# A block of layer norm, convolution and attention on Trainium2: three-tap convolution by pairs of tokens, the last waves grouped

## The chip, the cores and the metric

The kernel runs on the 8 cores of one Trainium2 chip as one program with no exchange between the cores. Each core computes 256 of the 2 x 1024 tokens. The time is device microseconds of the slowest core; lower is better. Engines by the profile's names: PE is TensorE (PEld its weight loads), DVE VectorE, ACT ScalarE, POOL GpSimd, SP the queue that issues most DMAs.

## The reference, cut to what matters

```python
x = L0_attn_inputs                                    # (2, 1024, 512) f32
mod = (silu(c) @ wmod).reshape(2, 6, 1, 512)
sa, ca, ga, sb, cb, gb = (mod[:, i] for i in range(6))
ga, gb = (2 * (g >= 0) - 1) * maximum(abs(g), 0.25) for g in (ga, gb)
h = layernorm(x) * (1 + ca) + sa
# attention: conv over 3 tokens, 512 -> 3 * 128, then 16 heads of 64 in blocks of 128 tokens
q, k, v = split(conv(h, conv_w, 'SAME') + conv_b, 3)
qh, kh, vh = (t @ w + b for t in (q, k, v))
p = softmax(where(causal, qh @ kh.T / 8, -1e9))
x = x + ga * (((p @ vh) @ wo + bo) @ proj_w + proj_b)
# feed forward
h = layernorm(x) * (1 + cb) + sb
x = x + gb * float16(h @ (weight * scales).T)
```

## The kernel before, in words

Everything is f32 except the mask (bf16), the feed-forward weights (f16, then rounded f32) and zeros for keeping TensorE busy. Channels lie on the 128 partitions, so 512 channels are DT = 4 tiles d. A core's 256 tokens (NT) are two blocks of 128, with one halo token at either end. The program is written out by hand, engine by engine: each engine runs its list in order, and semaphores (`wait_ge`, `then_inc`) tie the lists together. All loads go out at the start, in one order, on SP.

Start: VectorE takes layer norm statistics of x, TensorE transposes the normalised x, and VectorE computes `dot(part, d, weights)` (L504): modulation weights times the row of silu(c), which is spread over all partitions in `silu_row` by a copy out of PSUM bank 7 (L353), with the sum accumulated into one column of `modc`. Parts SCALE1 and SHIFT1 are computed as their weights arrive (`modulation1`); `scale1_of` (L515) adds one to the scale. ScalarE's `modulated` (L360) then writes h tile d, and GpSimd's `edges` (L281) zeroes the halo column outside the sequence.

Convolution: `conv_product` (L743) multiplies, for each d, tap t and part m (query, key, value), the weights `cw` (128x128) with 256 shifted columns of h: 4 x 3 x 3 = 36 products, accumulated in banks 4, 5, 6. ScalarE evicts c for m = 0 and 2, VectorE for m = 1, with the bias.

Attention: `qk_tile(j, m)` (L787) makes the 8 query and 8 key tiles, `values(i)` (L799) the 4 value products. Heads are taken in UNITS = 4 units u (two token blocks, two halves of the heads) and 8 waves w (two per unit, 4 heads each). Per unit: `scores(u)` (mask L811, products L816), per wave `maxima` (VectorE, L569), four exponentials with row sums (ScalarE, L399), `inverses` (VectorE, L573), `normalise` (GpSimd, L292; for the last wave `last_normalise` on VectorE, L586), `transpose_probs` (L829), `prob_columns` (L580; the last on ScalarE), and per unit `outputs(u)` (head outputs, L834), evicted by ScalarE. The last unit's are split in `last_outputs(0)` and `(1)`, around the transposes of wave 7. `out_product` (L872) and `project` (L883) follow, with proj_w and proj_b scaled by the gate on GpSimd (`gate_projection`, `gate_bias`) and added to x (`residual_bias`, L308). `late_dot` makes the remaining 16 dots (gate 1, shift 2, scale 2, gate 2), strewn over VectorE's list wherever it may have time. `rows_of` (L711) spreads a gate over rows in a bank. Second layer norm, transposes and the feed-forward products (L909, as high and low halves) come last.

## Time and profile before

| | |
|---|---|
| median of 4 runs | 82.89 us (82.81 to 82.92) |
| profiled execution | 83.21 us |
| its span on the slowest core | 81.2 us (all cores 80.4 to 81.2) |
| busy: PE, DVE, ACT, POOL | 73.8, 49.5, 36.4, 23.7 us |
| mean granted TensorE clock of the cores | 0.842 to 0.849 |
| moved by DMA | 13.46 MB, done about 43 us into the span |

The execution's time contains some 2 us around the span that no engine's instructions fill. Busy time is a share of the span and tells nothing of order; the chain that ended last does, since it follows each step back to what released it. The granted clock is a fraction of 2.4 GHz.

### The profile page before, as it was taken

Reading aid. Unit: us, or ns where it says so; the run is one execution under the profiler, and the core shown is the slowest. Engines: PE = TensorE matmul, PEld = TensorE weight load, DVE = VectorE, ACT = ScalarE, POOL = GpSimd, SP = SyncE. Lnnn points to the kernel's source line nnn. Section 1 sums busy time; section 2 is a strip of 40 time slices with the busy share of each in tenths; the row PEclk is TensorE's granted clock in tenths of the full one; section 3 lists DMA queues with packets and bytes.
Section 4 is the critical chain, followed back from the end, with each engine's and each line's share of the span. In section 5 each row is a group of like instructions: output and inputs, shape, how many; then the busy total and the mean of one; then the engine's idle time right before and its main releaser. Section 6 shows DMA issues by size and latency. Waiting matters only on the chain.

```text
span 81.2 us, 1207 instructions; the slowest of 8 cores (80.4 to 81.2 us)
## 1 busy us (share of the span) xinstructions
PE 73.8 (91%) x399; PEld 54.5 (67%) x399; DVE 49.5 (61%) x131; ACT 36.4 (45%) x119; POOL 23.7 (29%) x40
## 2 busy tenths in 40 slices
PE   4988689999999999999999999999997999899910
PEld 1344348888888888838774848878982888547900
DVE  1086457064400355595757596969899969884990
ACT  1592421102200016652995187877860235926520
POOL 6408200000100000000005938288594663320300
PEclk9999999988888888888888888888888888888887
DMA  0989999999999999999952000000000000000033
GB/s 1 203 283 246 329 307 324 313 343 344 370 303 367 303 359 323 326 385 315 322 210 80 2 0 8 0 0 0 0 0 0 8 0 0 0 0 0 0 129 129
DMA packets 3753, 13.46 MB, mean 166 GB/s; under 512 B 546, under 2 KB 802, under 8 KB 3236
## 3 DMA queue, kind: packets, MB, share of 16 engines
q1 hardware_dynamic: 3456, 13.24, 50.1%
q10 hardware_dynamic: 292, 0.15, 0.6%
q8 instruction: 3, 0.05, 0.3%
q14 instruction: 2, 0.02, 0.0%
HBM read 12.87 MB, written 0.52 MB: 165 GB/s over the span
## 4 chain that ended last, share of the span: by engine, by line
PE 71%; DMA 10%; DVE 9%; issue 4%; ACT 2%; SPq 1%; ACTq 0%
PE bank L743 22%; PE bank L787 10%; DMA mod_area<-mod 10%; PE bank L816 6%; PE bank L834 6%; PE bank L829 5%; PE bank L799 5%; PE bank L872 4%; PE bank L909 3%; PE bank L811 3%; PE bank L711 2%; DVE mod_area L504 2%; DVE mod_area L580 2%; PE bank L883 2%; PE bank L892 2%
## 5 line engine op out<-in xcount | busy, mean ns | idle before, releaser
L743 PE MATMUL bank<-h,cw 128*128 128x256 f32 x72 | 18.2, 422 | 0.3 <-ACT h L360 0.3
L743 PEld LDWEIGHTS bank<-h,cw 128*128 128x128 f32 x72 | 15.2, 213 | 3.4 <-DMA cw<-conv_w 0.8
L504 DVE SCALAR_TENSOR_TENSOR late_w<-late_w,silu_row 128x512 f32<-128x512 f32 x16 | 11.8, 751 | 6.5 <-DMA late_w<-mod_late 6.5
L292 POOL TENSOR_TENSOR mod_area<-mod_area,row_inv 128x512 f32<-128x512 f32 x7 | 7.6, 1091 | 26.5 <-DVE row_inv L573 26.3
L399 ACT ACTIVATE mod_area<-bank,neg_max 128x128 f32<-128x128 f32 x32 | 11.3, 380 | 3.5 <-DVE neg_max L569 3.5
L504 DVE SCALAR_TENSOR_TENSOR mod_area<-mod_area,silu_row 128x512 f32<-128x512 f32 x8 | 5.5, 688 | 6.0 <-DMA mod_area<-mod 6.0
L787 PE MATMUL bank<-c,w_qkv 128*128 128x256 f32 x32 | 8.9, 437 | 0.0
L718 PE MATMUL bank<-zeros 128*128 128x512 bf16 x21 | 7.2, 480 | 1.2 <-DVE zeros L517 1.2
L787 PEld LDWEIGHTS bank<-c,w_qkv 128*128 128x128 f32 x32 | 7.0, 222 | 1.7 <-issue 0.6
L399 ACT ACTIVATION_READ_ACCUMULATOR mod_area<-bank,neg_max 128x1 f32 x32 | 7.1, 221 | 0.0
L360 ACT ACTIVATE h<-bank,modc,scale 128x258 f32<-128x258 f32 x4 | 2.3, 566 | 10.6 <-DVE mod_area L504 10.6
L834 PE MATMUL bank<-mod_area,vh 128*64 128x128 f32 x64 | 6.4, 311 | 0.4 <-DVE mod_area L580 0.4
L569 DVE TENSOR_REDUCE neg_max<-bank 128x4 f32<-128x512 f32 x8 | 5.2, 685 | 2.5 <-PE bank L816 2.5
L834 PEld LDWEIGHTS bank<-mod_area,vh 128*64 128x64 f32 x64 | 5.0, 155 | 2.0 <-DVE mod_area L580 1.4
L816 PEld LDWEIGHTS bank<-kh,qh 64*128 64x128 f32 x64 | 4.6, 218 | 2.1 <-issue 2.1
L558 DVE TENSOR_SCALAR kh<-bank,vec 128x256 f32<-128x256 f32 x6 | 2.9, 484 | 4.6 <-PE bank L787 4.6
L829 PE MATMUL bank<-ident,mod_area 128*128 128x128 f32 x32 | 5.5, 313 | 0.0
L816 PE MATMUL bank<-kh,qh 64*128 64x128 f32 x64 | 5.4, 319 | 0.0
L872 PE MATMUL bank<-oT,wo_w 128*128 128x129 f32 (+1 forms) x32 | 5.1, 311 | 0.0
L580 DVE COPY mod_area<-bank 128x512 f32<-128x512 f32 x7 | 4.7, 678 | 0.3 <-PE bank L829 0.3
L799 PE MATMUL bank<-w_qkv,c 128*128 128x512 f32 x8 | 4.9, 699 | 0.0
L872 PEld LDWEIGHTS bank<-oT,wo_w 128*128 128x128 f32 x32 | 4.6, 223 | 0.2 <-ACT oT L407 0.2
(96 smaller groups left out, 103.1 us busy)
## 6 DMA issues: line engine op xcount, KB each, us to landing
late_w<-mod_late SPq DMA_DIRECT2D x4, 1024.0 KB, 24.0
cw<-conv_w SPq DMA_DIRECT2D x4, 576.0 KB, 12.8
mod_area<-mod SPq DMA_DIRECT2D x4, 512.0 KB, 11.6
w_qkv<-wqkv SPq DMA_DIRECT2D x3, 512.0 KB, 17.5
xr<-x SPq DMA_DIRECT2D x2, 256.0 KB, 3.6
wo_w<-wo SPq DMA_DIRECT2D x1, 512.0 KB, 25.7
w<-ffn_w SPq DMA_DIRECT2D x1, 512.0 KB, 24.5
scales<-ffn_s SPq DMA_DIRECT2D x1, 512.0 KB, 24.7
```

The lines of the kernel that those rows point to most:

```text
L292: nc.gpsimd.tensor_tensor(p, p, row_inv[:, w, :].unsqueeze(2).to_broadcast((P, HB, P)), ALU.mult).then_inc(norm_done, 1)
L399: ins = nc.scalar.activation(prob[:, w // 2 % 2, (w % 2) * HB + k, :], heads_of(s_bank(w))[:, k, :], ACT.Exp, bias=neg_max[:, w, k:k + 1], ...
L504: nc.vector.scalar_tensor_tensor(out=weights, in0=weights, scalar=1.0, in1=silu_row[:, :], op0=ALU.mult, op1=ALU.mult, accum_out=modc[:, p ...
L580: nc.vector.tensor_copy(probT[:, w // 2 % 2, (w % 2) * HB:(w % 2 + 1) * HB, :], heads_of(pt_bank(w))).then_inc(pt_done, 1)
L718: nc.tensor.matmul(b[:, :], zeros[:, 0:P], zeros[:, :], start=True, stop=True)
L743: return nc.tensor.matmul(bank[4 + m][:, 0:NT], cw[:, d, t, m * W:(m + 1) * W], h[:, d, t:t + NT], start=d == 0 and t == 1, stop=d == DT - ...
L787: nc.tensor.matmul(qk_bank(j, m)[:, 0:NT], w_qkv[:, m, js], c[:, m, :], start=True, stop=True).then_inc((q_ready, k_ready)[m], 1)
L799: nc.tensor.matmul(bank[V_BANK[i]][:, :], c[:, 2, ts], w_qkv[:, 2, ns], start=True, stop=True).then_inc(v_ready, 1)
L816: mm = nc.tensor.matmul(s_bank(2 * u + half)[:, blk(n)], qh[es, jb + n, blk(u // 2)], kh[es, jb + n, blk(u // 2)], start=False, stop=True, ...
L829: mm = nc.tensor.transpose(pt_bank(w)[:, blk(n)], prob[:, w // 2 % 2, (w % 2) * HB + n, :], ident[:, :])
L834: return nc.tensor.matmul(o_bank[half * E:(half + 1) * E, blk(n)], vh[:, u // 2, head * E:(head + 1) * E], probT[:, u % 2, half * HB + n, ...
L872: mm = nc.tensor.matmul(bank[WO_BANK][:, 0:cols.stop - cols.start], wo_w[:, j, :], oT[:, j, cols], start=j == 0, stop=j == JT - 1)
```

## The change

Four things are changed.

1. The convolution is computed for pairs of tokens. With taps w0, w1, w2 and inputs a, b, c, d the two outputs are (a - c) w0 + s and s' - (b - d) w2, where s and s' are half the sum and half the difference of (b + c)(w0 + w1 + w2) and (c - b)(w0 + w2 - w1). So four products of 128 columns stand in place of three of 256: `conv_product(d, i, m)` with i = MINUS, PLUS, DIRECT0, DIRECT2. VectorE makes the two weight combinations of each tile d (`conv_weights`), GpSimd the input combinations (`pairs`), and VectorE puts the outputs together (`conv_out`) after ScalarE has scaled the PLUS part and added the bias (`conv_plus`). u_minus and ht lie in the memory of qh and kh, which are written later.
2. The row of silu(c) stays in PSUM bank 7; every dot reads it there. The copy `silu_row` is gone. To free that bank, value products, head outputs and the first gate's rows share bank 6 (values 1 and 2 use 4 and 5).
3. Value products, the second half of the query and key tiles, and the gate's rows are reordered; ScalarE, VectorE and GpSimd are reordered with them, and each `inverses` of waves 2 and 4 now stands ahead of an eviction.
4. The transposes of waves 6 and 7 run together, then the projection, then all head outputs of the last unit. `scale2` is computed before the last inverses, and GpSimd waits for `last_normalise` before its second `residual_bias`.

```diff
+        u_minus, u_sum = views(q_area, (DT, 3 * W), (3 * W,))
+        ht, = views(k_area, (DT, 4, P))
-        V_BANK = [6, 7, 6, 7]
+        V_BANK, SILU_BANK = [6, 4, 5, 6], 7
+        DIRECT0, DIRECT2, PLUS, MINUS = range(4)
+
+        def conv_part(m, i):
+            return bank[4 + m][:, i * P:(i + 1) * P]
...
+            def pairs(d):
...
+                odd, even = h[:, d, 1:NT:2], h[:, d, 2:NT + 1:2]
+                pool.wait_ge(h_done, d + 1)
+                nc.gpsimd.tensor_tensor(ht[:, d, MINUS, :], even, odd, ALU.subtract).then_inc(ht_done, 1)
+                nc.gpsimd.tensor_tensor(ht[:, d, PLUS, :], odd, even, ALU.add).then_inc(ht_done, 1)
+                edges(d)
+                pool.wait_ge(edge_done, d + 1)
+                nc.gpsimd.tensor_tensor(ht[:, d, DIRECT0:DIRECT2 + 1, :], tokens(0), tokens(2), ALU.subtract).then_inc(ht_done, 1)
...
+            normalise(6)
+
+            pool.wait_ge(last_norm_done, 1)
             residual_bias(1)
...
-            act.wait_ge(silu_ready, 1)
-            nc.scalar.copy(silu_row[:, :], bank[7][:, :]).then_inc(silu_done, 1)
...
+            def conv_plus(m):
+
                 act.wait_ge(conv_ready, m + 1)
...
+                nc.scalar.activation(plus_c[:, m, :], conv_part(m, PLUS), ACT.Identity, bias=vec[:, V_CB + m:V_CB + m + 1],
+                                     scale=0.5).then_inc(plus_done, 1)
...
-                nc.vector.scalar_tensor_tensor(out=weights, in0=weights, scalar=1.0, in1=silu_row[:, :], op0=ALU.mult,
+                nc.vector.scalar_tensor_tensor(out=weights, in0=weights, scalar=1.0, in1=bank[SILU_BANK][:, :], op0=ALU.mult,
...
+            def conv_weights(d):
+
+                dve.wait_ge(cw_in[d], 16)
+                nc.vector.tensor_tensor(u_sum, cw[:, d, 0, :], cw[:, d, 2, :], ALU.add).then_inc(u_step, 1)
+                dve.wait_ge(u_step, d + 1)
+                nc.vector.tensor_tensor(u_minus[:, d, :], u_sum, cw[:, d, 1, :], ALU.subtract).then_inc(u_done, 1)
+                nc.vector.tensor_tensor(cw[:, d, 1, :], u_sum, cw[:, d, 1, :], ALU.add).then_inc(u_done, 1)
...
+                dve.wait_ge(plus_done, m + 1)
+                for n, half in enumerate((0.5, -0.5)):
+                    nc.vector.scalar_tensor_tensor(out=half_c[:, m, n, :], in0=conv_part(m, MINUS), scalar=half, in1=plus_c[:, m, :],
+                                                   op0=ALU.mult, op1=ALU.add).then_inc(c_step, 1)
+                for n, (part, op) in enumerate(((DIRECT0, ALU.add), (DIRECT2, ALU.subtract))):
+                    dve.wait_ge(c_step, 2 * m + n + 1)
+                    nc.vector.tensor_tensor(c[:, m, n:NT:2], half_c[:, m, n, :], conv_part(m, part), op).then_inc(c_done[m], 1)
...
+                for n, i in enumerate((MINUS, PLUS)):
+                    pe.wait_ge(u_done, 2 * d + n + 1)
+                    pe.wait_ge(ht_done, 3 * d + n + 1)
+                    for m in range(3):
+                        conv_product(d, i, m)
+                pe.wait_ge(ht_done, 3 * d + 3)
...
             maxima(2)
             maxima(3)
-            late_dot(SCALE2, 2)
+            inverses(2)
             prob_columns(0)
-            inverses(2)
             prob_columns(1)
...
             transpose_probs(6)
+            transpose_probs(7)
             project(0)
-            last_outputs(0)
-            transpose_probs(7)
+            outputs(3)
             out_product(1, 0)
-            last_outputs(1)
-
             out_product(1, 1)
```

First place: VectorE's list at the modulation of tiles 0 and 1, before the change.

```order
L504 SCALAR_TENSOR_TENSOR mod_area,modc<-mod_area,silu_row 128x512
L515 TENSOR_SCALAR scale<-modc 128x1
L504 SCALAR_TENSOR_TENSOR mod_area,modc<-mod_area,silu_row 128x512 x2
L515 TENSOR_SCALAR scale<-modc 128x1
L504 SCALAR_TENSOR_TENSOR mod_area,modc<-mod_area,silu_row 128x512 x2
```

And after it (q_area holds the weight combinations).

```order
L529 SCALAR_TENSOR_TENSOR mod_area,modc<-mod_area,bank 128x512
L540 TENSOR_SCALAR scale<-modc 128x1
L529 SCALAR_TENSOR_TENSOR mod_area,modc<-mod_area,bank 128x512
L546 TENSOR_TENSOR q_area<-cw 128x384
L548 TENSOR_TENSOR q_area<-q_area,cw 128x384
L549 TENSOR_TENSOR cw<-q_area,cw 128x384
L529 SCALAR_TENSOR_TENSOR mod_area,modc<-mod_area,bank 128x512
```

Three additions of 384 columns stand between the dots of one tile and the next. GpSimd has these four in each tile where it had the third alone (k_area is ht here):

```order
L300 TENSOR_TENSOR k_area<-h 128x128
L301 TENSOR_TENSOR k_area<-h 128x128
L291 TENSOR_TENSOR h<-h,vec 128x2
L304 TENSOR_TENSOR k_area<-h 128x256
```

Second place: TensorE's list from the convolution to the first probability transposes, before.

```order
L743 MATMUL bank<-h,cw 128x256 x36
L787 MATMUL bank<-c,w_qkv 128x256 x8
L799 MATMUL bank<-w_qkv,c 128x512
L811 MATMUL bank<-mask,ident_b 128x512 x2
L816 MATMUL bank<-kh,qh 128x128 x8
L711 MATMUL bank<-ident,gates 128x128 x4
L787 MATMUL bank<-c,w_qkv 128x256 x4
L799 MATMUL bank<-w_qkv,c 128x512
L787 MATMUL bank<-c,w_qkv 128x256 x4
L799 MATMUL bank<-w_qkv,c 128x512
L811 MATMUL bank<-mask,ident_b 128x512 x2
L816 MATMUL bank<-kh,qh 128x128 x8
```

And after, from the last tile of the convolution.

```order
L786 MATMUL bank<-k_area,q_area 128x128 x3
L786 MATMUL bank<-k_area,cw 128x128 x9
L832 MATMUL bank<-c,w_qkv 128x256 x8
L842 MATMUL bank<-w_qkv,c 128x512 x3
L854 MATMUL bank<-mask,ident_b 128x512 x2
L859 MATMUL bank<-k_area,q_area 128x128 x8
L842 MATMUL bank<-w_qkv,c 128x512
L832 MATMUL bank<-c,w_qkv 128x256 x8
L753 MATMUL bank<-ident,gates 128x128 x4
L854 MATMUL bank<-mask,ident_b 128x512 x2
L859 MATMUL bank<-k_area,q_area 128x128 x8
```

All four value products now stand ahead of the second eight query and key tiles, and nothing stands between the first transposes and the scores behind them.

Third place: VectorE's list at the last waves, before and after.

```order
L580 COPY mod_area<-bank 128x512
L573 RECIPROCAL row_inv<-row_sum 128x4
L586 TENSOR_TENSOR mod_area<-mod_area,row_inv 128x512
L681 TENSOR_SCALAR scale<-modc 128x4
L580 COPY mod_area<-bank 128x512
L565 TENSOR_TENSOR w<-w,scales 128x2048
```

```order
L621 COPY mod_area<-bank 128x512
L614 RECIPROCAL row_inv<-row_sum 128x4
L627 TENSOR_TENSOR mod_area<-mod_area,row_inv 128x512
L529 SCALAR_TENSOR_TENSOR late_w,modc<-late_w,bank 128x512
L621 COPY mod_area<-bank 128x512
L606 TENSOR_TENSOR w<-w,scales 128x2048
```

The small operation on scale has gone from behind the last normalisation, and a dot stands in its place.

## Rows read from the trace of the kernel before

**Rows 1.** The page: share of the span by engine; chain that ended last by engine.
```profile
PE 73.8 (91%) x399; PEld 54.5 (67%) x399; DVE 49.5 (61%) x131; ACT 36.4 (45%) x119; POOL 23.7 (29%) x40
...
PE 71%; DMA 10%; DVE 9%; issue 4%; ACT 2%; SPq 1%; ACTq 0%
```

**Rows 2.** Windows: us, busy us (instructions) of each engine, granted TensorE clock, DMA share, GB/s.
```profile
12.00:14.00 2.00, 1.96 (x9) 1.77 (x10) 1.46 (x5) 0.01 (x1) 0.17 (x1) 1.00 1.03 330
14.00:22.00 8.00, 8.00 (x35) 6.82 (x34) 2.92 (x10) 1.68 (x3) 0.46 (x3) 0.87 1.00 340
22.00:30.00 8.00, 8.00 (x32) 6.79 (x31) 1.80 (x5) 0.47 (x1) 0.25 (x2) 0.81 1.00 332
```

**Rows 3.** Chain that ended last, in order of time: start us, us, what.
```profile
12.04 18.24 PE bank L743 x72
...
46.15 1.21 PE bank L829 x8
47.36 1.05 PE bank L799 x2
...
54.45 1.21 PE bank L834 x16
...
57.97 0.69 DVE mod_area L580
...
58.88 1.62 issue
...
62.38 1.27 PE bank L834 x8
...
66.60 1.29 PE bank L872 x8
```

**Rows 4.** Timeline of VectorE and GpSimd, 9 to 12 us: start us, us, what.
```profile
9.70 0.69 DVE L504 SCALAR_TENSOR_TENSOR mod_area<-mod_area,silu_row 128x512 f32<-128x512 f32 x1 [0.51 <-DMA mod_area<-mod]
...
11.98 0.19 POOL L281 TENSOR_TENSOR h<-h,vec 128x2 f32<-128x2 f32 x1 [3.37 <-ACT h L360]
```

**Rows 5.** Groups by line and shape: busy us, mean ns of one, idle before and releaser.
```profile
L314 POOL TENSOR_TENSOR h_lo<-h,h_hi 128x256 fp32r<-128x256 f32 x2 | 1.5, 730 | 5.2 <-DVE h L615 3.1 <-ACT h L422 2.1
...
L615 DVE TENSOR_SCALAR h<-bank,scale,modc 128x128 f32<-128x128 f32 x4 | 1.4, 404 | 1.2 <-PE bank L898 1.2
...
L281 POOL TENSOR_TENSOR h<-h,vec 128x2 f32<-128x2 f32 x4 | 0.8, 192 | 12.7 <-ACT h L360 12.7
...
L623 DVE TENSOR_TENSOR h_lo<-h,h_hi 128x256 fp32r<-128x256 f32 x2 | 0.8, 424 | 0.1
```

**Rows 6.** Timeline of VectorE and GpSimd, 55 to 64 us.
```profile
55.17 1.27 POOL L303 TENSOR_TENSOR pb_rows<-ga_rows,pb_rows 128x512 f32<-128x512 f32 x1
...
55.69 1.30 DVE L504 SCALAR_TENSOR_TENSOR late_w<-late_w,silu_row 128x512 f32<-128x512 f32 x1
...
58.76 2.94 POOL L308 TENSOR_TENSOR xr<-xr,pb_rows 128x512 f32<-128x512 f32 x2
58.84 1.74 DVE L586 TENSOR_TENSOR mod_area<-mod_area,row_inv 128x512 f32<-128x512 f32 x1
...
60.50 1.23 DVE L681 TENSOR_SCALAR scale<-modc 128x4 f32<-128x4 f32 x1
...
63.52 1.56 POOL L318 CAST wT<-w 128x512 fp32r<-128x512 f16 x2 [1.82 <-DVE w L565]
...
63.98 0.68 DVE L592 TENSOR_TENSOR xr<-bank,xr 128x512 f32<-128x512 f32 x1
```

**Rows 7.** Tile cw: the issues (duration, first and last start us) and their landing times.
```profile
L217 SPq DMA_DIRECT2D cw<-conv_w x4: 432/586/1003, 2.1 to 6.1; - x4
...
DMA to landing us min/median/max: 9.0/12.8/15.2
```

**Rows 8.** Timeline of ScalarE from 38 to 41 us.
```profile
38.97 0.36 ACT L399 ACTIVATE mod_area<-bank,neg_max 128x128 f32<-128x128 f32 x1
...
40.34 0.49 ACT L386 ACTIVATE qh<-bank,bq 128x256 f32<-128x256 f32 x1
```

More of the change, by code:

```diff
@@ L322, in _ @@
             gate_projection()
-            for w in range(2, 2 * UNITS - 2):
-                normalise(w)
+            normalise(2)
+            normalise(3)
             gate_bias()
-            normalise(2 * UNITS - 2)
+            normalise(4)
+            normalise(5)
             residual_bias(0)
+            normalise(6)
+            pool.wait_ge(last_norm_done, 1)
             residual_bias(1)
@@ L441, in _ @@
             keys(3)
-            values(0)
-            act.wait_ge(ga_ready, 1)
-            nc.scalar.copy(ga_rows[:, :], bank[GA_BANK][:, :]).then_inc(ga_done, 1)
+            for i in range(3):
+                values(i)
             queries(4)
             exponentials(0)
+            values(3)
             queries(5)
@@ L450, in _ @@
             queries(7)
-            values(1)
-            values(2)
+            act.wait_ge(ga_ready, 1)
+            nc.scalar.copy(ga_rows[:, :], bank[GA_BANK][:, :]).then_inc(ga_done, 1)
             exponentials(2)
             exponentials(3)
-            values(3)
             exponentials(4)
+            outputs(0, 0)
             exponentials(5)
-            outputs(0, 0)
             exponentials(6)
@@ L673, in _ @@
             maxima(7)
-            late_dot(GATE2, 0)
+            late_dot(SCALE2, 3)
+            dve.wait_ge(dot_done[SCALE2], DT)
+            nc.vector.tensor_scalar(scale2[:, :], modc[:, SCALE2, :], 1.0, None, ALU.add).then_inc(scale2_done, 1)
             prob_columns(4)
@@ L679, in _ @@
             last_normalise()
-            dve.wait_ge(dot_done[SCALE2], DT)
-            nc.vector.tensor_scalar(scale2[:, :], modc[:, SCALE2, :], 1.0, None, ALU.add).then_inc(scale2_done, 1)
+            late_dot(GATE2, 0)
             prob_columns(6)
             scale_ffn()
-            late_dot(GATE2, 1)
             residual(0)
             norm2_variance(0)
+            late_dot(GATE2, 1)
             norm2(0)
@@ L738, in _, with conv_product @@
                         nc.tensor.transpose(bank[d][:, 0:NT + 2:NT + 1], halo_x[:, blk(d)], ident[0:2, 0:2]).then_inc(t1_ready, 1)
-            def conv_product(d, t, m):
-                return nc.tensor.matmul(bank[4 + m][:, 0:NT], cw[:, d, t, m * W:(m + 1) * W], h[:, d, t:t + NT],
-                                        start=d == 0 and t == 1, stop=d == DT - 1 and t == 2)
+            def conv_product(d, i, m):
+                weights = u_minus[:, d, m * W:(m + 1) * W] if i == MINUS else cw[:, d, (0, 2, 1)[i], m * W:(m + 1) * W]
+                return nc.tensor.matmul(conv_part(m, i), weights, ht[:, d, i, :], start=d == 0 and i == MINUS, stop=d == DT - 1,
+                                        skip_group_check=True)
             keep_clock(3, bank[4])
@@ L912, in feed_forward @@
                     mm.then_inc(f_ready, 1)
-            for j in range(HB):
+            for j in (0, 1):
+                qk_tile(j, 0)
+            for j in (0, 1):
+                qk_tile(j, 1)
+            for j in (2, 3):
                 for m in range(2):
```

126 lines of the change are left out of this document (57 added, 69 removed).

## The prediction

> **What bounds the kernel now.** I read the shares and the chain first. TensorE is busy 91% of the span and holds 71% of the chain that ended last [rows 1]; so a shorter TensorE program shortens the run, as far as nothing else becomes late. The windows say which clock to cost it at: 1.00 of 2.4 GHz up to 14 us, 0.87 on average in the next eight, 0.81 from 22 us on, at full load [rows 2]; I take 0.81 after 15 us. The chain in order of time then gives the landmarks [rows 3]. The convolution runs from 12.04 for 18.24 us without a gap and ends at T = 30.28. The first probability transposes begin at S = 46.15, 15.87 after T. The one long hole is at 58.88, where the chain stands in VectorE; the first half of the last head outputs starts only at 62.38. The last piece of the output product ends at 67.89. From there to the end the program is the same on both sides.
>
> **Part 1, the convolution.** Before: 36 products of 256 columns, two passes each, 18.24 / 72 = 0.253 us a pass. After: 48 products of 128 columns, 96 passes. The nearest row is the output product, also 128x128 f32 weights against 128 columns: 8 passes in 1.29 us, 0.161 us a pass at clock 0.81 [rows 3]. Half the columns so cost 64% of a pass, not 50%. 96 x 0.161 = 15.46 us, against 18.24: 2.8 us less of TensorE. The Trainium skill, "TensorE: Matmul & The Clock Gate", section Back-to-back issue gap, has an isolated matmul at 134 cycles for 128 columns and 262 for 256; by that, as an estimate, a pass would be 0.130 us and the convolution 12.4 us. I go by the row, since it has a weight load in every pass as the new products have; a pass of half the old cost is rival 2.
>
> What feeds it is longer. Per input tile d VectorE gains three additions of 128x384, and GpSimd gains two operations of 128 columns and one of 256 on strided reads of h. VectorE's 256 columns cost 0.42 us [rows 5] and 512 cost 0.69 [rows 3], so 384 cost 0.56 and three 1.7 us. GpSimd has 0.19 for 2 columns and 0.73 for 256 [rows 5], so 0.46 for 128: a tile costs 0.46 + 0.46 + 0.19 + 0.73 = 1.84. And the two hinder each other. A VectorE operation with two SBUF operands, issued at 55.69 while GpSimd ran from 55.17 to 56.44, took 1.30 us instead of 0.69; a tiny one issued at 60.50 ended only with GpSimd's pair, at 61.7. One with a PSUM operand beside a GpSimd cast, at 63.98, took its plain 0.68 [rows 6]. So I let the new additions alternate with GpSimd, one at a time, and the two dots (now with a PSUM operand) run free.
>
> Walk, tile 0: its dots start at 9.70 and GpSimd can touch h 2.28 later, at 11.98 [rows 4]; VectorE is free at 11.2; its conv_w tile has landed at 2.1 + 9.0 = 11.1, the last one at 6.1 + 15.2 = 21.3 [rows 7]. Sum 11.2 to 11.76, difference of weights to 12.36, then GpSimd's difference to 12.82, VectorE's last addition to 13.38, GpSimd's sum to 13.84, edges and the double difference to 14.8. TensorE starts at 12.87 instead of 12.04 and is short of input by small bits in this tile, offset by the full clock: it leaves tile 0 near 16.65. For the later tiles the same walk has the double difference at 18.4, 22.1 and 25.7, while TensorE wants it at 18.7, 22.5 and 26.4 (24 passes, 3.87 us a tile). So it is just covered: T' = 16.65 + 3 x 3.87 = 28.3. In the walk tile 2's small operation scale1_of meets a running GpSimd operation; I add 0.2 for a part of that: **T' = 28.5, gain 1.8.** The dots on the late modulation weights come behind the c operations, later than before, so they wait for no load and cost nothing here.
>
> **Part 2, the way out of the convolution.** Before, ScalarE and VectorE each evicted c while TensorE finished. Now the bank of m = 0 is complete 8 passes = 1.29 before T'; ScalarE's scaled part takes 0.37 (an exponential of 128 columns, [rows 8]), then four VectorE operations of 128 columns. These cost 0.29 by the slope above, or 0.40 by the 128-column row [rows 5]; I take 0.25 from one to the next, since they overlap. c of m = 0 is there at T' + 0.2, m = 1 at T' + 1.2, m = 2 at T' + 2.2. TensorE takes two query tiles first (1.05), so only the first 0.2 is lost (0.8 by the upper price). **+0.2.**
>
> **Part 3, the order up to S.** All four value products now stand before the second half of the query and key tiles. The work is the same (a value product, 1.05, is moved from after S to before it [rows 3]), but ScalarE is behind: query tile 4 is ready 11 after T' (0.2, eight tiles of 0.525, four value products of 1.05, scores 1.8, one tile), the four exponentials of wave 0 take 1.37 by their starts [rows 8], the eviction of values(3) 0.5, and only then comes queries(5), at T' + 13.2 to 13.7; TensorE wants its bank at T' + 13.6: **+0.15.** Exponentials of wave 1 and queries 6 and 7 then end at T' + 15.95, where TensorE, after the gate rows, stands at T' + 15.5 in front of scores(1): **+0.45.** In all the second transposes' landmark is S' = T' + 15.87 + 1.05 + 0.8 = T' + 17.75.
>
> **Part 4, S to the head outputs of wave pair 0.** values(3) no longer fills the time between the transposes and scores(2), and inverses(2) now stands ahead of both probability evictions. The maxima (512 columns, priced as the eviction of 0.69 [rows 3], overlapping) let the exponentials of wave 2 start 0.75 after S' and end at S' + 2.15; the inverse is there at 2.3, two evictions at 3.6. TensorE arrives at S' + 3.03: **+0.55.** Behind that the walk finds every input in time (pt 3 at 7.7 against 7.8; normalise(4) and (5) at 7.6 and 9.1 against 9.0 and 9.7).
>
> **Part 5, the last waves.** Before, last_normalise was issued at 58.84 beside GpSimd's residual_bias pair (2.94 us for two), scale2 waited behind it and the eviction of wave 6 behind both [rows 3, 6]. From 57.97, where the eviction before began, to 62.38 TensorE did one set of head outputs (1.21), one wave of transposes (half of the 1.21 of two) and a 512-column product (1.05) [rows 3], 2.9 in all, so the hole cost 1.5. Now scale2 is computed earlier, and GpSimd's second residual_bias waits for last_norm_done, so last_normalise runs alone (0.7, done about S' + 13.0). Transposes 6 and 7 run together at S' + 13.8, the projection covers both evictions, and head outputs 3 start at S' + 16.15 without a wait. **-1.5.** Queued behind that new GpSimd wait are residual_bias(1), the weight casts and the first rstd. The rstd's variance is at S' + 18.1, norm2(0) done at 19.6 and TensorE at its transposes at 19.7: no cost, but no cover left either; 0.1 goes here. SILU's copy, dropped from ScalarE, was off the path: 0.
>
> **Sum.** -1.8 + 0.2 + 0.15 + 0.45 + 0.55 - 1.5 + 0.1 = -1.85, rounded to -1.9. The profiled execution had 83.21 for a span of 81.2, the median is 82.89, 0.3 lower. 82.89 - 1.9 = **81.0 us**.
>
> **Rivals.**
> 1. Slower than before: VectorE and GpSimd set the convolution's pace. GpSimd's new operations read every second element; the row I cost them by reads densely. If an element costs twice (0.73, 0.73, 0.19, 1.27), the walk, with each addition waiting out the other engine, has the last double difference at 30.0 instead of 25.7, T' = 30.0 + 12 x 0.161 = 31.9 and the kernel at 84.4. It decides from an element cost of about 1.65 times the dense one, where T' = 30.4 eats the 1.9. For it: the 1.30 us and 1.23 us rows; against: 1.3 us of slack between 25.7 and need plus dots that are out of the contention.
> 2. TensorE paced by columns: half of 0.253, 0.127 a pass [rows 3]. Then the last double difference rules: 25.7 + 12 x 0.127 = 27.2, 1.3 better: 79.7. Against it: the 0.161 row.
> 3. scale1_of is shut out in every tile, and the c operations cost 0.40. VectorE's loop then grows by up to 0.7 a tile, T' = 29.2, and 0.6 more is lost in part 2: 82.3. For it: the tiny operation of 1.23 us [rows 6]; against: that had 4 columns, this one. The Trainium skill, "SBUF — State Buffer", section Who interferes with whom, says a tensor_scalar can take the mode that needs both ports and is then shut out for the whole instruction; by that this rival would be the rule. The row at 60.50 agrees with it; none shows it for one column.
> 4. The gain is eaten: T' at 29.5 and one more late eviction in parts 3 and 4, where the walk's margins are 0.1. Within 0.2% of before.
>
> **Chances.** Forecast 0.48, rival 1 (past its point) 0.19, rival 2 0.11, rival 3 0.15, rival 4 0.07. A measurement tells about 0.2%, 0.17 us. Faster 0.74, same 0.07, slower 0.19. The range must leave out no more than 0.2: from rival 2 with a little less stall, 79.5, to just past no change, 83.3. The forecast's own range is 80.2 to 81.9.
>
> **What would show it.** In the changed profile: L786 with 96 passes and a total near 15.6 us, from about 12.9 to 28.5, and pitch 0.161, not 0.130; its idle time before it under 0.5 us and from GpSimd's tiles; VectorE's additions of 384 columns at 0.56 where GpSimd rests and over 0.9 where not; TensorE waiting some 0.4 for ScalarE's queries before scores(1) and 0.5 for an eviction before the first head outputs; no hole near the last waves, last_normalise near 0.7; the last output product near 66. The prediction is wrong if TensorE waits more than 1 us in tiles 1 to 3 of the convolution, if the pass is far from 0.161, or if norm2(0) comes after the output product.

## The result and the profile after

The changed kernel takes 79.72 us in the median of 7 runs (76.05 to 80.27), the kernel before 82.94 (82.76 to 83.66, 10 runs). The forecast was 81.0. Its executions fall in two groups: either all cores keep a mean granted clock of 0.97 or more (76.05, 76.10, 76.22), or one or more pairs of neighbouring cores end with a mean of 0.85 (79.4 to 80.3). I call such a core limited. The three without a limited core give the ratio 0.9175, 95% interval [0.915, 0.9199]; most cores of the kernel before are limited, so this ratio holds both less work and a higher clock. On two other chips the changed kernel's median was 77.56 and 77.36 (e9 and r13 below). The profiled execution took 76.10, with a span of 74.3 on core 2.

Shares of the span, the granted clock in 40 slices, and the chain that ended last, from its page:

```profile
span 74.3 us, 1295 instructions; the slowest of 8 cores (73.4 to 74.3 us)
PE 60.5 (81%) x420; PEld 44.5 (60%) x423; DVE 55.3 (74%) x154; ACT 35.8 (48%) x119; POOL 30.6 (41%) x52
...
PEclk9999999999999999999999999999999999999999
...
PE 24%; ACT 23%; DMA 18%; DVE 17%; issue 7%; SPq 5%; POOL 2%; ACTq 0%; DVEq 0%
DMA cw<-conv_w 18%; ACT mod_area L425 13%; PE bank L832 6%; PE bank L842 5%; ACT h_hi L448 4%; SPq L226 3%; PE bank L859 3%; PE bank L786 3%; DVE neg_max L610 3%; ACT q_area L412 2%; DVE xn L670 2%; DVE mod_area L529 2%; PE bank L940 2%; PE
```

Against [rows 1] TensorE fell from 71% of the chain to 24%, and ScalarE (23%), DMA (18%) and VectorE (17%) stand close to it: no single engine bounds the kernel now. And the clock, 0.81 from 22 us on in [rows 2], is full. The chain in order of time:

```profile
5.09 13.14 DMA cw<-conv_w
18.25 0.57 DVE q_area L546
...
23.02 2.15 PE bank L786 x16
25.59 0.49 DVE half_c L591 x2
26.62 3.69 PE bank L832 x16
...
41.45 1.14 PE bank L859 x16
...
53.28 1.16 PE bank L903 x8
54.44 1.05 PE bank L890 x16
...
59.82 0.56 POOL rstd L271
60.41 0.82 DVE xn L650
61.27 0.45 PE bank L923 x2
```

The long convolution piece of [rows 3] is gone; the transfer of a tile of conv_w and, behind it, VectorE's additions (L546 to L549) stand in its place. Query tiles begin at 26.62 instead of 30.28, and the hole at 58.88 in [rows 3] has closed. What TensorE waits for (total, times, longest):

```profile
PE bank L786 <- DVE q_area L548: 1.5, 2, 0.7
PE bank L890 <- DVE mod_area L621: 1.4, 2, 1.2
...
PE bank L923 <- DVE xn L650: 0.9, 1, 0.9
PE bank L786 <- POOL k_area L300: 0.8, 2, 0.5
...
PE bank L832 <- ACT q_area L412: 0.7, 1, 0.7
```

Tile 1 of the convolution on the three engines, and a small operation ahead of it (start us, us):

```profile
12.88 0.62 POOL L304 TENSOR_TENSOR k_area<-h 128x256 f32<-128x256 f32 x1
13.03 0.15 DVE L540 TENSOR_SCALAR scale<-modc 128x1 f32<-128x1 f32 x1
...
14.55 0.56 DVE L546 TENSOR_TENSOR q_area<-cw 128x384 f32<-128x384 f32 x1 [0.77 <-DMA cw<-conv_w]
15.14 0.64 DVE L548 TENSOR_TENSOR q_area<-q_area,cw 128x384 f32<-128x384 f32 x1
15.70 0.75 DVE L549 TENSOR_TENSOR cw<-q_area,cw 128x384 f32<-128x384 f32 x1
14.54 0.82 POOL L300 TENSOR_TENSOR k_area<-h 128x128 f32<-128x128 f32 x1 [1.05 <-ACT h L385]
15.33 0.71 POOL L301 TENSOR_TENSOR k_area<-h 128x128 f32<-128x128 f32 x1
16.58 0.62 POOL L304 TENSOR_TENSOR k_area<-h 128x256 f32<-128x256 f32 x1
15.88 0.91 PE L786 MATMUL bank<-k_area,q_area 128*128 128x128 f32 x6 [0.73 <-DVE q_area L548]
16.62 2.23 PE L786 MATMUL bank<-k_area,cw 128*128 128x128 f32 x18
19.58 0.91 PE L786 MATMUL bank<-k_area,q_area 128*128 128x128 f32 x6 [0.72 <-DVE q_area L548]
```

TensorE does a tile in 3.0 us and starts one every 3.4 to 3.8 (12.12, 15.88, 19.58, 23.02): it now waits for its input, 0.73, 0.72 and 0.46 ahead of tiles 1 to 3. Ahead of tiles 1 and 2 VectorE's additions are what ends last, and they had begun only when their tile of conv_w landed, at 14.55 and 18.25; ahead of tile 3 it is GpSimd's first difference (L300). The additions and GpSimd's operations overlap (15.14 to 16.45 against 14.54 to 16.04) and are only stretched; they don't take turns.

**Spans at one clock.** Since the clock changes per pair of cores, I compare the spans of single cores by their mean clock: below 0.86 (limited, written ".85" here; in the kernel before that is 0.81 from about 15 us on) and above 0.96 (written "1.00"). Cores between the two are left out of both. The kernel before stands here as it ran beside e1 to e4, the changed one as in the result, over all 12 executions whose cores are on record.

| kernel | at .85 (cores) | at 1.00 (cores) |
|---|---|---|
| before | 80.94 (114) | 76.28 (37) |
| changed | 77.66 (28) | 73.89 (68) |

The runs beside later experiments have the kernel before at 80.93 to 81.06 and 76.07 to 76.53, and the changed one at 78.25 (4 cores) and 74.37 to 74.52. So the work is worth 2.7 to 3.3 us on limited cores and 1.6 to 2.4 at full clock. The clock is worth 3.8 more to the changed kernel wherever it stays up (77.66 against 73.89; 4.7 to the kernel before). The median of 79.72 contains the first alone, since a single limited pair sets the time.

### The profile page after: what moved, and what is told of

Its sections match the earlier page's. It is cut to its first block, busy times and chain, and to the rows that moved or that the text cites. A ratio compares the mean times of both kernels' runs of the same rounds, so it can differ in the third digit from the quotient of the medians.

```text
span 74.3 us, 1295 instructions; the slowest of 8 cores (73.4 to 74.3 us)
## 1 busy us (share of the span) xinstructions
PE 60.5 (81%) x420; PEld 44.5 (60%) x423; DVE 55.3 (74%) x154; ACT 35.8 (48%) x119; POOL 30.6 (41%) x52
## 3 DMA queue, kind: packets, MB, share of 16 engines
HBM read 12.87 MB, written 0.52 MB: 180 GB/s over the span
## 4 chain that ended last, share of the span: by engine, by line
PE 24%; ACT 23%; DMA 18%; DVE 17%; issue 7%; SPq 5%; POOL 2%; ACTq 0%; DVEq 0%
DMA cw<-conv_w 18%; ACT mod_area L425 13%; PE bank L832 6%; PE bank L842 5%; ACT h_hi L448 4%; SPq L226 3%; PE bank L859 3%; PE bank L786 3%; DVE neg_max L610 3%; ACT q_area L412 2%; DVE xn L670 2%; DVE mod_area L529 2%; PE bank L940 2%; PE bank L903 2%; PE bank L890 1%
## 5 line engine op out<-in xcount | busy, mean ns | idle before, releaser
L529 DVE SCALAR_TENSOR_TENSOR late_w<-late_w,bank 128x512 f32<-128x512 f32 x16 | 10.5, 676 | 0.0
L786 PE MATMUL bank<-k_area,cw 128*128 128x128 f32 x72 | 9.0, 280 | 0.0
L786 PEld LDWEIGHTS bank<-k_area,cw 128*128 128x128 f32 x72 | 8.6, 191 | 0.1
L412 ACT ACTIVATE q_area<-bank,bq 128x256 f32<-128x256 f32 x8 | 3.8, 498 | 3.7 <-PE bank L832 3.7
L786 PE MATMUL bank<-k_area,q_area 128*128 128x128 f32 x24 | 3.6, 287 | 2.3 <-DVE q_area L548 1.5
L529 DVE SCALAR_TENSOR_TENSOR mod_area<-mod_area,bank 128x512 f32<-128x512 f32 x8 | 5.4, 678 | 0.0
L300 POOL TENSOR_TENSOR k_area<-h 128x128 f32<-128x128 f32 x4 | 2.4, 598 | 6.6 <-ACT h L385 6.6
L786 PEld LDWEIGHTS bank<-k_area,q_area 128*128 128x128 f32 x24 | 3.0, 191 | 3.2 <-issue 3.2
L859 PEld LDWEIGHTS bank<-k_area,q_area 64*128 64x128 f32 x64 | 3.9, 187 | 1.7 <-issue 1.7
L271 POOL TENSOR_TENSOR rstd<-vare,neg_half 128x1 f32<-128x1 f32 x5 | 3.0, 604 | 4.1 <-DVE vare L520 3.1
L859 PE MATMUL bank<-k_area,q_area 64*128 64x128 f32 x64 | 4.6, 285 | 0.0
```

The costliest lines, as they stand in the source:

```text
L412: nc.scalar.activation(qh[:, j, :], qk_bank(j, 0)[:, 0:NT], ACT.Identity, bias=bq8[:, j:j + 1], scale=QSCALE).then_inc(q_done, 1)
L529: nc.vector.scalar_tensor_tensor(out=weights, in0=weights, scalar=1.0, in1=bank[SILU_BANK][:, :], op0=ALU.mult, op1=ALU.mult, accum_out=mo ...
L786: return nc.tensor.matmul(conv_part(m, i), weights, ht[:, d, i, :], start=d == 0 and i == MINUS, stop=d == DT - 1, skip_group_check=True)
L859: mm = nc.tensor.matmul(s_bank(2 * u + half)[:, blk(n)], qh[es, jb + n, blk(u // 2)], kh[es, jb + n, blk(u // 2)], start=False, stop=True, ...
```

## Experiments

Each comparison has the kernel before on the same chip: medians of 83.52 (e1 to e4), 83.43 (e5 to e8), 80.09 (e9 to e12; this chip lowers the clock later and raises it again), 83.39 (r13 to r16) and 83.79 (r17, r18).

**e1, e2: which part moves the clock.** e1 is the kernel before with the pairwise convolution alone; e2 is the changed kernel with the old convolution; the diff is e2's.

```diff
             for d in range(DT):
-                pairs(d)
+                edges(d)
...
-                conv_weights(d)
...
+                return nc.tensor.matmul(bank[4 + m][:, 0:NT], cw[:, d, t, m * W:(m + 1) * W], h[:, d, t:t + NT],
```

> The kernel before with the pairwise convolution alone (row of silu(c), order of the attention and last waves as before). Load theory: the level of 0.81 that TensorE falls to about 15 us into the kernel before comes from its dense use in the convolution of all cores; the new convolution, 1.5 times shorter in TensorE's work and with waits, keeps 1.00 on most cores, so spans fall to about 76 to 77 us at clock over 0.97 and the time to 78 to 79 where no die is limited. Order theory (the clock is kept because the attention has more waits in the new order): the clock stays near 0.85 on all cores here, and the time falls only by the convolution's own part, 2 to 3 us, to 80 to 81.

> The changed kernel with the old convolution (36 products of 256 columns); everything else as changed. Load theory: the clock is 0.84 to 0.85 on all cores as in the kernel before, the time 82 to 83 (the last waves give 1.5, the new order of the attention takes some 1 back). Order theory: clock over 0.97 and a time near 78.

e1 took 79.61 (77.78 to 80.87). Its spans at 1.00 are 74.88, on 32 of 40 cores; 2 cores are limited, with 78.9, and 6 lie between, at 0.88 to 0.91. e2 took 83.32, ratio 0.9991 [0.9932, 1.005], with 80.71 at .85 on 64 of 80 cores and 75.22 at 1.00. In the kernel before, 114 of 152 cores were limited beside them. So the new convolution alone takes away most of the limiting, and the rest of the change alone doesn't. The time of e1 is nevertheless above the 78 to 79 of the load theory, because of the 8 cores below full clock. At full clock the convolution is worth 1.3 to 1.4 us of span on either kernel (75.22 - 73.89, 76.28 - 74.88). Windows of e2's core 0 and of cores 2 and 1 of the changed kernel (us, busy us of PE, PEld, DVE, ACT, POOL, granted clock, DMA share, GB/s):

```profile
14.00:16.00 2.00, 2.00 (x11) 1.75 (x10) 0.57 (x2) 0.57 (x1) 0.20 (x1) 1.00 0.98 303
16.00:18.00 2.00, 2.00 (x9) 1.69 (x9) 1.45 (x5) 0.03 (x1) 0.00 (x0) 0.82 1.00 332
```

```profile
14.00:16.00 2.00, 1.27 (x12) 1.11 (x11) 1.42 (x3) 0.47 (x1) 1.46 (x3) 1.00 1.00 323
16.00:20.00 4.00, 3.28 (x28) 3.12 (x29) 3.53 (x9) 0.57 (x1) 2.51 (x6) 1.00 0.98 315
```

```profile
12.00:14.00 2.00, 1.98 (x10) 2.00 (x11) 1.65 (x6) 0.20 (x1) 1.31 (x3) 0.58 1.06 362
14.00:16.00 2.00, 2.00 (x12) 2.00 (x12) 1.90 (x3) 0.37 (x1) 1.54 (x3) 0.56 0.94 308
16.00:20.00 4.00, 4.00 (x38) 3.95 (x37) 3.65 (x9) 0.57 (x1) 2.26 (x5) 1.00 0.99 320
```

Core 1 spent the first tile near the 1.2 GHz level, after the rest of TensorE ahead of it, and still ended at 74.1. It also had no rest at all from 14 to 20 us (2.00 of 2.00, 4.00 of 4.00 busy), on the new products of 128 columns, and went on at 1.00.

**e3, e5: are the rests the cause?** The kernel before, with GpSimd fills after each h tile that hold back `edge_done`, on which all of a tile's products wait: 9 fills, then 13.

```diff
+                if d < DT - 1:
+                    for k in range(PAUSE):
+                        nc.gpsimd.memset(pace[:, d * PAUSE + k, :], 0.0)
...
-                pe.wait_ge(h_done, d + 1)
+                pe.wait_ge(edge_done, d + 1)
```

> The kernel before, with its own convolution, in which each of the tiles 1 to 3 starts only after GpSimd has filled 9 unused buffers (about 4.7 us from tile to tile, against 3.8 of TensorE's work at full clock). No work is taken away. Load theory: if rests of 0.8 us a tile are enough, the clock stays at 1.00 and the kernel with added waiting is faster than before, spans near 78 us; if they are not, the clock falls to 0.81 and the spans are 3 to 4 us longer than before. Work theory (what counts is how much TensorE computes, not its rests): the clock falls as before and the time is 85 to 87.

> As the run with pauses, with 13 buffers filled between tiles instead of 9 (6.3 us from tile to tile by the 0.472 us a fill took there; 3.8 of TensorE's work at full clock). The first pauses were eaten: TensorE rested only some 0.2 us before the clock fell. Load theory: with rests of 2.4 us a tile the level stays at 1.00 on most cores; the convolution ends near 34.6 us instead of 30.3, and behind it the full clock gives back more (a core of the kernel before is 4.7 us shorter at 1.00 than at 0.85), so the spans are 80.5 to 81.5, about as before. Work theory: 0.81 from 16 us on as before, spans 85 and more.

e3: 83.72, with 60 of 80 cores limited, the same share as before; it made a rest of only 0.2 us, so it told nothing. e5: 88.55, ratio 1.0604 [1.0443, 1.0765], where the load theory had spans of 80.5 to 81.5; the limited cores have 86.53, and the 8 at 1.00 have 81.66. Its rests are real (2.09 us ahead of tile 1 on core 0), and yet 17 of its 32 cores are limited, against 52 of 88 of the kernel before beside it. Core 0:

```profile
14.00:15.00 1.00, 1.00 (x6) 0.87 (x5) 0.00 (x0) 0.26 (x1) 1.00 (x3) 1.00 1.05 304
15.00:16.00 1.00, 0.90 (x5) 0.45 (x3) 0.00 (x0) 0.00 (x0) 1.00 (x3) 1.00 0.98 318
16.00:17.00 1.00, 0.00 (x0) 0.00 (x0) 0.87 (x4) 0.00 (x0) 1.00 (x3) 0.83 0.98 355
17.00:18.00 1.00, 0.00 (x1) 0.04 (x1) 0.59 (x2) 0.29 (x1) 1.00 (x4) 0.81 1.02 304
```

The first tile of 256-column products ended at 15.9, and the clock fell behind it with the engine at rest. Neither that rest nor the one ahead of tile 3 (1.23) brought it back: the window 35 to 50 of this core still has 0.81.

**e6, e7: the rests filled.** The changed kernel with products into an unused bank ahead of tiles 1 to 3, e6 two with data, e7 four with zeros.

```diff
+                if d > 0:
+                    for k in range(4):
+                        nc.tensor.matmul(bank[0][:, :], zeros[:, 0:P], zeros[:, :], start=True, stop=True)
```

> The changed kernel with two more products of 256 columns ahead of each of the tiles 1 to 3 of the convolution, on the tile before's own weights and data, into a bank that nobody reads (0.43 us each at full clock, in TensorE's waits of 0.7 to 0.9). Load theory: the level falls to 0.81 near 16 us on all or nearly all cores, spans 78 or more, where the changed kernel has 73.9 at 1.00 and 77.7 at 0.85. If the level is set by something else: as the changed kernel, at most 0.3 us more, with free dies as often.

> The changed kernel with four more products of 512 columns on zeros (bf16, 0.21 us each) in the same places as the run with data. If TensorE's busy time sets the level: as the run with data. If the current that real data draw sets it: the level stays as in the changed kernel, and the time too.

e6: 81.27 (77.65 to 82.13), a pair at 0.85 in 3 of 5 runs; the load theory had nearly all cores limited, so it missed. e7: 77.69 (77.3 to 79.58), no core under 0.95 in 4 runs, ratio 0.93 [0.9145, 0.9456]. A busy TensorE in the rests is not enough to lower the clock, not even on real data: core 3 of e6 goes from tile to tile nearly without a rest and stays at 1.00.

```profile
20.00:26.00 6.00, 6.00 (x50) 5.90 (x51) 3.42 (x10) 0.94 (x2) 2.95 (x6) 1.00 1.04 338
```

That data count and zeros don't would fit the two medians, but with 3 pairs of 20 against 0 of 16 it isn't shown. e7 also gives the clean price of a pass: from the start of a tile's 24 passes to the start of the fill behind them, both without a wait, 17.60 to 20.27.

```profile
17.60 0.83 PE L786 MATMUL bank<-k_area,q_area 128*128 128x128 f32 x6
...
20.27 1.03 PE L793 MATMUL bank<-zeros 128*128 128x512 bf16 x4
```

**e8, r14, e10: without the three filling products ahead of the convolution** (e10 on the kernel before).

```diff
-            keep_clock(3, bank[4])
```

> The changed kernel without the three products on zeros that stand ahead of the convolution to keep TensorE busy. Load theory: TensorE starts the convolution after a longer rest (1.9 us instead of 1.1), more cores begin it at half the clock (0.50 to about 15.5 us, as three cores of the changed kernel's profile do), which costs nothing since tile 1 waits for its weights anyway, and the level of 0.81 comes less often: free dies in more than half of the runs, median under 78. Rival: the half clock costs a late tile 0, about 1 us, and the 0.81 comes as often.

> The kernel before without the three products on zeros ahead of the convolution. Start theory (TensorE's dense work in the first 3 to 4 us of the convolution decides the level for the rest of the run): cores that start at half clock lose about 1.7 us in tile 0, but fewer cores are limited; free cores span 76.5 to 78, limited ones 81; if less than a quarter of the cores is limited the median is 79 to 81. Density theory (the whole convolution's density decides): as the kernel before, 0.85 on most cores and 83, since the later tiles stay dense.

> The changed kernel itself, as the mark for the three beside it. If the level is set by the load in TensorE's first stretch of dense products, some pairs of cores stay at a granted clock near 1.00 and others fall: 76 us when none falls, 79.3 to 80.3 when one does, and spans at one clock of 77.7 (at .85) and 73.9 (at 1.00), against 80.9 and 76.3 in the kernel before. If the chips alone made the difference between the earlier comparisons, the kernel before should show as many free cores as this one in the same set of runs.

> The changed kernel without the three filling products ahead of the convolution. Theory (the rest before tile 0 lets the engine begin the convolution at 1.2 GHz, so that less load meets the moment at which the level falls): fewer cores at .85 than in the changed kernel on this same chip, a median 1 to 3 us below it wherever that one has limited cores, and the same span at 1.00 (74.0 to 74.5, up to 0.5 more for the slow start). Rival (the level goes by the chip, and the earlier 76.7 was luck): the same share of limited cores as the changed kernel, and the same median within 0.5.

e8: 76.72 (76.41 to 78.76), no core limited in 6 runs. This looked like a remedy until both ran on one chip: r13, the changed kernel, 77.36 (76.44 to 80.7) with a pair limited in 2 of 6 runs; r14 76.99 (76.54 to 80.87), in 1 of 6; ratios 0.9226 [0.9148, 0.9303] and 0.9228 [0.9186, 0.9269]. No difference is shown, and none of the versions tried is shown to beat the changed kernel. e10 took 80.29 beside 80.09 for the kernel before, and since that chip limits no core to 0.85 it decides nothing between its two theories. In r13's set 70 of the 88 cores of the kernel before were limited, against 4 of the changed kernel's 48: the chip alone doesn't explain it, the kernel does.

**e4: the last waves alone**, on the kernel before (transposes 6 and 7 together, `outputs(3)` after the projection, GpSimd's wait, earlier scale2).

> The kernel before with the last waves' part alone: transposes 6 and 7 together, then the projection, then the last head outputs; scale2 earlier; GpSimd's second residual_bias waits for last_normalise. By the prediction 1.5 us less than before, 81.4, at clock 0.85 on all cores. Rival: the hole at the last waves is refilled by another wait (the eviction of wave 7, or the second layer norm), under 0.6 us less.

82.07, ratio 0.9872 [0.979, 0.9954]. All its cores are limited, with spans of 79.5 against 80.94: -1.44, as forecast.

**e9, e11, r15: without bank and new order.** e9 is the changed kernel again; e11 and r15 are the kernel before with convolution and last waves (e11 without the filling products).

> The changed kernel itself, for the share of limited cores on this chip beside the same with no keep-busy products. If the keep-busy products matter: some cores in most executions at 0.85 with spans near 77.7, the others at 0.97 to 1.00 with 73.9; median 78 to 80. If the former run without them was only on a kinder chip: no more limited cores than it had (none under 0.94), median 76 to 77.

> The kernel before with the pairwise convolution and the last waves' part, without the new order of the attention, without the row of silu(c) in PSUM, and without the keep-busy products. If the new order costs what the prediction says (1.15 us, with the bank's gain near nothing), this is 0.5 to 1 us faster than the changed kernel without the keep-busy products, spans 73.5. If the free bank and the lighter dots carry part of the gain, it is slower by 0.5 to 1.5: in the run with the convolution alone VectorE's dots were held up beside GpSimd.

> The kernel before with the pairwise convolution and the last waves together, but with its order of values, maxima and inverses and with the row copied to SBUF; the filling products stay. Against the changed kernel at equal clock this prices the rest of the change, the bank for the row and the new order. By my prediction that rest costs 1.15, so this kernel's spans would be 76.5 at .85 and 72.8 at 1.00, below the changed kernel's 77.7 and 73.9. By the rival (bank and order gain, since the dots no longer read two SBUF operands and values stand where TensorE would wait) they are 0.3 to 0.8 above it: 78.1 and 74.4.

Spans at 1.00 are 74.52 for e9 and 74.41 for e11, 74.37 for r13 and 74.45 for r15. Twice the bank and the new order together come to nothing at full clock; my 1.15 of cost isn't there, nor the rival's gain of 0.3 or more.

The medians are a little apart all the same: 77.56 against 77.98, and 77.36 against 78.0. In r15 13 of 48 cores lie between 0.87 and 0.96. Its core 0 kept 1.00 in the convolution's later tiles and lost it inside the attention, where TensorE has no rest (2.00 of 2.00 busy from 36 to 38, still at 1.00). Core 2 of the changed kernel, second row, rests 2.5 us in this stretch and stays at 1.00.

```profile
36.00:50.00 14.00, 14.00 (x104) 9.72 (x104) 11.22 (x30) 11.27 (x53) 7.07 (x7) 0.86 0.63 174
```

```profile
36.00:50.00 14.00, 11.45 (x103) 8.56 (x102) 10.19 (x27) 11.14 (x54) 7.65 (x7) 1.00 0.45 152
```

So the clock can fall in a second place, and the waits that the new order makes may be what keeps it up there. No run separates the two, and the intervals of r13 and r15 overlap ([0.9148, 0.9303] and [0.9257, 0.9394]).

**e12: VectorE's additions left out** (the middle tap's weights stand in; the filling products ahead of the convolution are left out too).

> The changed kernel without the keep-busy products and without VectorE's three additions per tile; the middle tap's weights stand in for both combinations, so the values of the convolution are not the reference's. If VectorE's additions set the pace of the convolution, as the changed kernel's trace reads (tile 2 and 3 wait for them or for GpSimd behind them), it ends about 1.5 us earlier and the time falls by 1 to 1.5; if the loads of conv_w and GpSimd do, by under 0.5. With TensorE's rests shorter, more cores may be limited to 0.81.

77.48 beside e9's 77.56; at 1.00 73.77 beside 74.52, less than the 1 to 1.5 expected. Twelve operations of 0.55 to 0.75 less give 0.75 us: TensorE waits 1.5 for GpSimd's k_area instead. The missing filling products add little to this (74.24 in r14 against 74.37 in r13).

**r16, r17, r18: the row back in SBUF**, for all dots (r16), for the eight beside the convolution (r17), for the sixteen late ones (r18, whose diff this is).

```diff
+            act.wait_ge(silu_ready, 1)
+            nc.scalar.copy(silu_row[:, :], bank[7][:, :]).then_inc(silu_done, 1)
...
+                row = silu_row if part in LATE_SLOT else bank[SILU_BANK]
```

> The changed kernel with the row copied by ScalarE to SBUF again and read there by every dot. If the dots with a PSUM operand are what frees VectorE from GpSimd, dots beside GpSimd go from 0.68 to 0.75 or more, some to 1.3, and the span at equal clock is 0.3 to 1.0 longer. If they do not matter (what I costed at 0), the span at equal clock is within 0.2 of the changed kernel.

> The changed kernel with the row in SBUF only for the eight dots on the weights of the first modulation (those beside the convolution's tiles); the sixteen late dots read the bank. All dots on SBUF cost 2.45 at full clock (spans of 76.82 against 74.37). If that is paid in the convolution, where GpSimd's pairs now run beside these dots, this kernel shows nearly all of it: 76.3 to 76.8. If it is paid later, beside GpSimd's normalise in the waves, this kernel is within 0.4 of the changed one: 74.2 to 74.8.

> The reverse: the row in SBUF for the sixteen late dots, the bank for the first eight. If the cost of all dots on SBUF is paid in the waves, spans of 76.3 to 76.8 at full clock, with TensorE waiting near 2.5 for the probability evictions and 1.5 for norm2 as in the kernel with all dots on SBUF. If it is paid in the convolution, 74.2 to 74.8.

Medians 79.21, 76.89, 78.75; spans at 1.00, against r13's 74.37 with no dot on SBUF: 76.82 (+2.45), 74.77 (+0.4), 76.26 (+1.9). r17 and r18 ran on another chip, where the kernel before has 76.53 instead of 76.25, so their +0.4 and +1.9 may be 0.3 too large. The whole is more than twice what I had expected of it (0.3 to 1.0), and two thirds to four fifths of it are paid in the waves. No core of r16 was limited, so at .85 it isn't measured. One late dot of r18, then the same one in the changed kernel, each issued beside GpSimd's `pb_rows`:

```profile
47.81 1.80 DVE L533 SCALAR_TENSOR_TENSOR late_w<-late_w,silu_row 128x512 f32<-128x512 f32 x1
...
47.80 1.27 POOL L327 TENSOR_TENSOR pb_rows<-ga_rows,pb_rows 128x512 f32<-128x512 f32 x1
...
PE bank L894 <- DVE mod_area L625: 2.5, 2, 1.4
...
PE bank L927 <- DVE xn L654: 1.5, 1, 1.5
```

```profile
47.51 0.68 DVE L529 SCALAR_TENSOR_TENSOR late_w<-late_w,bank 128x512 f32<-128x512 f32 x1
...
47.49 1.27 POOL L326 TENSOR_TENSOR pb_rows<-ga_rows,pb_rows 128x512 f32<-128x512 f32 x1
```

With both inputs in SBUF the dot takes 1.80 and ends 0.54 after GpSimd's operation; with one in PSUM it takes 0.68. Behind it in VectorE's list stand the probability evictions and norm2: TensorE's waits for them grow from 1.4 and 0.9 to 2.5 and 1.5, 1.7 of the 1.9.

## Why the prediction was wrong

The direction was right, the size too small: -1.9 forecast, -3.2 by the medians, and 76.1 wherever no pair is limited, below the range. Two things failed: the clock was taken over from the old trace, and the convolution was mis-sized. The bank was costed at nothing, which hid two large terms that cancel. At the clock that the prediction used, its terms measure as follows. These are spans of limited cores, and each row goes from one kernel to the next.

| term | forecast | measured | from |
|---|---|---|---|
| parts 1 and 2, the convolution | -1.6 | -3.05 | e2 80.71, changed 77.66 |
| parts 3 and 4, the order, with the bank | +1.15 | +1.2 | e4 79.5, e2 80.71 |
| part 5, the last waves | -1.4 | -1.44 | before 80.94, e4 79.5 |
| sum | -1.85 | -3.28 | |
| a clock that stays up | 0 | -3.8 more | changed 77.66 and 73.89 |

**The clock (what bounds the kernel): failed.** "I take 0.81 after 15 us" carried the clock of one trace over to another kernel, and no rival gave it a price. On 68 of the changed kernel's 96 cores, and on 40 of 48 in r13, the clock stays above 0.96: 3.8 us of span. e1 and e2 show that the new convolution does it. Why it does is open. Rests as such don't save a core (e5) and needn't be there (core 1 of the changed kernel, core 3 of e6, e7). The start at half clock isn't it either: core 2 of the changed kernel began the convolution at full clock and kept it, and a longer rest ahead of it changed nothing that shows (r14). What is left is untested: the smaller amount of TensorE work in the convolution (96 passes of 128 columns for 72 of 256), or the form of the products.

**Part 1, the convolution, -1.8: mis-sized.** The pass of 0.161 came from 8 passes in 1.29 and held the end of the last one. In e7 24 passes take 2.67 from start to start, 0.111 each at full clock, which is 0.137 at 0.81. The changed kernel's own group of 18 passes takes 2.29 with 0.28 for the last (the mean of one in its group), which gives (2.29 - 0.28) / 17 = 0.118, or 0.146 at 0.81. So 96 passes were costed 1.4 to 2.3 us too dear. The Trainium skill, "TensorE: Matmul & The Clock Gate", section Back-to-back issue gap, gave an estimate of 0.130 at 0.81 by its 134 cycles against 262; the trace lies between the two.

The walk was pessimistic too. It had the engines alternate, with over 0.9 expected of an addition beside GpSimd, and had the last double difference done at 25.7. The additions took 0.64 and 0.75 there, the double difference was done at 24.38 (23.77 + 0.61), and tile 0 began at 12.12 instead of 12.87. The first sign of being wrong that it named came: TensorE waited more than 1 us ahead of tiles 1 to 3, 1.9 in all at full clock.

No trace has a limited core of the changed kernel, so its convolution there is an estimate from these rows: tile 3 begins near 23.0, its 24 passes at 0.137 to 0.146 end near 26.5, some 2 us ahead of the 28.5 forecast, and with 0.4 more lost in part 2 that is about what is missing in the table. Rival 2's number, 79.7, is the median, but not for its reason. It had the last double difference rule the end of the convolution; in the changed kernel's trace TensorE begins tile 3 when GpSimd's first difference is there (23.02) and runs on without waiting for the double one. That the number fits is luck.

The 3.05 goes by the changed kernel of the result; by r13's 78.25 (4 cores, another chip) it is 2.5. Alone on the kernel before the convolution has about 2.0, from two limited cores of e1. All are above the 1.6.

**Part 2, +0.2:** TensorE waits 0.57 for c; the four operations take 0.49 and 0.47 in overlapping pairs. Missed by 0.4.

**Parts 3 and 4, +1.15:** right at the clock that they were costed at, as a sum and in their members. TensorE's three waits in e2's core 0, a limited core, are for the bank of ScalarE's queries, in front of scores(1), and ahead of the first head outputs:

```profile
44.16 1.34 PE L819 MATMUL bank<-c,w_qkv 128*128 128x256 f32 x4 [0.18 <-ACT q_area L411]
...
46.29 0.70 PE L841 MATMUL bank<-mask,ident_b 128*128 128x512 bf16 x2 [0.26 <-ACT q_area L411]
...
51.97 1.28 PE L877 MATMUL bank<-mod_area,vh 128*64 128x128 f32 x16 [0.67 <-DVE mod_area L612]
```

Forecast were 0.15, 0.45 and 0.55. At full clock TensorE comes sooner and waits longer at the same places: 0.7, 0.6 and 1.2 in the changed kernel.

**The bank, costed at nothing ("SILU's copy ... was off the path: 0").** The copy was off the path; the dots' second SBUF operand wasn't. At full clock order and bank together are worth 0 (r15), and r16 takes them apart: r15 has the old order and the row in SBUF, r16 the new order and the row in SBUF, so there the order costs 76.82 - 74.45 = 2.4, and the bank gives 2.45 back (76.82 - 74.37). The price of a dot was in the prediction's text, 1.30 instead of 0.69 in [rows 6], and I used it for the convolution alone. What the bank is worth in the old order, and what either is worth at .85, isn't measured.

**Part 5, -1.5:** -1.44 in e4. last_normalise took 0.69, and head outputs 3 stand behind the projection with no hole. The last check missed: norm2(0) comes at 61.22, 0.9 after the output product's end, which the prediction had named as a sign of being wrong. Ahead of its residual VectorE has scale_ffn, 56.70 to 57.93.

**Rivals 1, 3, 4:** strided reads cost GpSimd 0.46 to 0.82 for 128 columns and 0.62 for 256, not twice the dense 0.73: rival 1 is out. Rival 3 had scale1_of shut out in each tile. At 13.03 it took 0.15, within GpSimd's operation of 12.88 to 13.50 (the fence on tile 1), so it isn't shut out at one column. The four-column one of the same trace began within GpSimd's operation and ended with it, at 53.0:

```profile
51.71 1.28 POOL L331 TENSOR_TENSOR xr<-xr,pb_rows 128x512 f32<-128x512 f32 x1
...
52.44 0.57 DVE L717 TENSOR_SCALAR scale<-modc 128x4 f32<-128x4 f32 x1
```

In r18 it took 1.12. The Trainium skill, "SBUF — State Buffer", section Who interferes with whom, says that a tensor_scalar can take the mode with both ports and may then be shut out for the whole instruction. The trace agrees for four columns (0.57; another of four columns, at 31.82 with GpSimd at rest, took 0.17), and shows none of it for one. Rival 4 is out by the medians.

## What to carry to other kernels

Don't carry a granted clock from one kernel to the next as a constant: give it a rival with a price (here 3.8 of 81), and compare variants by cores at the same clock. Take a pass's price from start to start of a stretch without a wait, not from a short group with the end of its last pass in it. Where a change moves an operand out of SBUF, look at every instruction that reads it beside GpSimd, and at what is queued behind it.

## What was not expected of the hardware

- The clock goes by pairs of cores (0 and 1, 2 and 3, ...): in the changed kernel's 12 executions 14 pairs have 0.85 on both cores and none on one alone, beside 0.96 to 1.00 elsewhere; in 8 of 24 dies one pair is limited and the other not.
- It depends on the chip: one lowered it later and raised it again (in e9's core 0 the window 28 to 44 has 0.86, and 44 to 74 has 0.98), with a median of 80.09 for the kernel before against 82.9 to 83.8 on others.
- Additions with both inputs in SBUF, beside GpSimd, take 0.63 to 0.75 instead of 0.56 each, but a dot took 1.80 instead of 0.68: beside GpSimd the price ranges from under 0.1 to over 1 us.
- Leaving out 7.6 us of VectorE's additions (three groups of four, 556, 595 and 749 ns each) gave 0.75 us.
